# Cross-attention and gated experts in two layers: scores in 64x64 array tiles, normalisation on GpSimd, and one written order per engine

## The chip, the core and the metric

The kernel runs on one core of one Trainium2 chip. A core has five engines that work side by side and meet through semaphores: PE (TensorE, matmul), DVE (VectorE), ACT (ScalarE), POOL (GpSimd) and SP (SyncE, which here only issues DMAs). Each engine takes its instructions strictly in the order of its own program; an instruction that waits for a semaphore holds back all that stand behind it on that engine. The metric is device time of one execution in microseconds, as the median of the runs shown.

## What is computed

The input is 32 sequences of 64 tokens with 128 features (`x`), and a context of the same shape (`ctx_1024`). Four residual steps follow one another:

```python
x = x + _L0_xattn_ref(_layernorm(x), ctx_1024, Wq, Wk, Wv, Wo, bo)  # 16 heads of 8, softmax over 64 context tokens
x = x + _L0_ffn_ref(_layernorm(x), Wg, W1, b1, Wo, bo)   # 8 experts, all computed; gates of the top 2, others 0
x = x + _L1_xattn_ref(ctx_1024, _layernorm(x), Wq)       # one head of 128, causal, key = value
x = x + _L1_ffn_ref(_layernorm(x), W_r, W_k, W_v, mu_r, mu_k)   # token shift, relu squared, sigmoid gate
```

```python
def _layernorm(x, axis=-1, eps=1e-05):
    m = jnp.mean(x, axis=axis, keepdims=True)
    v = jnp.var(x, axis=axis, keepdims=True)
    return (x - m) / jnp.sqrt(v + eps)
```

## The kernel before

The tokens are cut into 8 groups of 256 (four sequences, two tiles of 128 tokens). A group passes through four phases: F (context and query projections), A (16-head attention), B (gated experts) and C (the second layer). Within the kernel every engine has a `stage(name, n, i)` function; a name such as `S`, `T` or `E` is one step, `n` its number within the group and `i` the group.

The order is written by hand, one table per engine, in three parts: a list for steps 0 to 5, one for the loop over steps 6 and 7, and one for steps 8 to 12. An entry `E3+1` is step `E`, number 3, of the group that is one step further behind than its phase says. So at any time an engine works on about four groups: F of one, A of the one before, B of the one before that, C of older ones. `steps` (line 323) walks these tables.

The steps that the change and the prediction touch:

- `F_ag`, `B_ag`, `C_ag`, `C_ag4` are the four layernorms (F, B, C, D). DVE takes the moments (line 610) and aggregates them (618), POOL adds epsilon (427) and raises to the power -0.5 (429), and DVE subtracts the mean and multiplies (line 626, in `F_T`, `B_T`, `C_T`, `C_x4`), in two instructions of 128x128, one per token tile. PE then transposes the result (864).
- `F_q` on ACT (502) copies the transposed queries from PSUM into `qm`, a zeroed buffer in which each quarter of the 128 feature rows has its own place: four instructions of 32 rows. `K` on POOL (441) multiplies the transposed keys of one sequence by a head mask, 4 heads x 64 keys, into `kbd`.
- `S` on PE (941): per sequence two fp32 matmuls, 128 rows deep, 128 columns of `qm`, 256 columns of `kbd`, into PSUM bank `SC + n % 2`. `M` and `S` on DVE (680, 686) take the row maximum and subtract it, `S` on ACT (516) is the exponential, `T` transposes (951), splits into two fp16 parts (521, 691), and `V` on PE (965 to 967) multiplies with the values.
- `R` and `O` on DVE normalise, `O` on PE transposes back, and `O` on ACT (528) puts the four 64x64 quarters in place, because tokens of two sequences lie interleaved there. `Y` is the output projection and the residual.
- `Q0` to `Q11` on DVE are the gate of the experts (`Q0` is line 742), `E0` to `E15` the experts: three fp16 matmuls of 512 columns on PE, a tanh on ACT (`U`), a gated product on DVE (795), a scaling on ACT (552) and an addition on POOL (450, 455).
- `W_...` are the weights, once: SP loads them (354 to 370), DVE subtracts a column from `W1` (`W_adj`, 640), puts the bias there (`W_small`, 656), and only then PE transposes `W1` in eight pieces `W0` to `W7` (899), which ACT and DVE split into fp16 parts. `B_T` of group 0 waits for all eight.

## Time and profile before

| | |
|---|---|
| three runs | 304.47, 305.83, 301.9 us; median 304.47 us |
| span of the profiled execution (first to last instruction) | 299.9 us |
| median less this span | 4.6 us |
| PE busy | 252.1 us (84%) |
| DVE busy | 243.9 us (81%) |
| ACT busy | 216.0 us (72%) |
| POOL busy | 140.5 us (47%) |
| granted TensorE clock | full in the first 37 of 40 slices of the span, about half in the last three (mean 0.962) |
| DMA | 8.50 MB, mean 28 GB/s |

The profiler gives one execution by its span; how the timed runs compare with it is seen from the difference in the table. "Busy" is the time in which at least one instruction of the engine was running; instructions of one engine overlap at their ends, so the distance from one start to the next is what an instruction really costs the engine. The first 47 us are the head (weights, first group), from there the groups follow at an even distance, and the last 30 us are the tail, in which only group 7 is left.

### The profile page before, as it was taken

How to read it: one execution, taken by the hardware profiler on the slowest of the kernel's cores; microseconds unless marked ns; L12 is line 12 of the kernel's file. 1: busy time of each engine (PE TensorE's matmuls, PEld its weight loads, DVE VectorE, ACT ScalarE, POOL GpSimd, SP SyncE). 2: the span in 40 equal slices, each digit the busy share in tenths (PEclk: the TensorE clock that was granted, in tenths of full speed). 3: DMA queues.
4: the chain of work that ended last, by engine and by line, in shares of the span. 5: the costliest groups of instructions: out<-in, count | busy, mean ns of one | idle time of the engine just before them, and what ended most of it. 6: DMA issues, size and time to landing. Idle time of an engine off the chain costs nothing. (4 is left out here: it accounts for less than half of the span.)

```text
span 299.9 us, 6385 instructions
## 1 busy us (share of the span) xinstructions
PE 252.1 (84%) x1628; PEld 162.5 (54%) x1628; DVE 243.9 (81%) x869; ACT 216.0 (72%) x615; POOL 140.5 (47%) x237
## 2 busy tenths in 40 slices
PE   3739777998999989989899989999999979885554
PEld 1518454465567756666465746666676546443231
DVE  4099989989999999999989999999899997663121
ACT  3408756988799969976898679879987985873201
POOL 5301311748464753666068555827473473482010
PEclk9999999999999999999999999999999999999555
DMA  4910100200200030001100110000001000000000
GB/s 137 289 49 0 56 1 2 71 1 2 70 4 1 0 91 1 2 1 47 44 0 0 35 52 0 22 22 13 2 2 37 0 2 12 26 0 19 2 0 17
DMA packets 13887, 8.50 MB, mean 28 GB/s; under 512 B 1144, under 2 KB 12832, under 8 KB 13856
## 3 DMA queue, kind: packets, MB, share of 16 engines
q1 hardware_dynamic: 11248, 6.91, 8.2%
q10 hardware_dynamic: 2608, 1.25, 1.5%
q8 instruction: 12, 0.20, 0.3%
q14 instruction: 19, 0.16, 0.2%
HBM read 7.10 MB, written 1.05 MB: 27 GB/s over the span
## 5 line engine op out<-in xcount | busy, mean ns | idle before, releaser
L455 POOL TENSOR_TENSOR accp<-accp,wg 128x256 f32<-128x256 f32 x96 | 70.5, 735 | 48.3 <-ACT wg L552 44.4
L552 ACT ACTIVATE wg<-gb,comb 128x256 f32<-128x256 f32 x128 | 61.5, 504 | 8.0 <-DVE gb L795 4.0
L795 DVE SCALAR_TENSOR_TENSOR gb<-th,ps 128x256 f32<-128x256 f32 x128 | 52.7, 412 | 9.6 <-ACT th L542 8.5
L542 ACT ACTIVATE th<-ps 128x256 f32<-128x256 f32 x128 | 48.6, 382 | 12.2 <-PE ps L1003 10.6
L1001 PE MATMUL ps<-w1h,xh 128*128 128x512 f16 x128 | 49.0, 382 | 7.0 <-DVE gb L795 6.0
L1003 PE MATMUL ps<-w1h,xl 128*128 128x512 f16 x128 | 48.5, 379 | 0.0
L1002 PE MATMUL ps<-w1l,xh 128*128 128x512 f16 x128 | 48.5, 379 | 0.0
L941 PE MATMUL ps<-kbd,qm 128*128 128x256 f32 x128 | 35.4, 403 | 2.1 <-issue 1.8
L441 POOL TENSOR_TENSOR kbd<-kT,headmask 128x256 f32<-128x256 f32 x32 | 23.1, 736 | 14.8 <-ACT kT L492 14.8
L941 PEld LDWEIGHTS ps<-kbd,qm 128*128 128x128 f32 x128 | 24.0, 201 | 8.4 <-issue 3.4
L1001 PEld LDWEIGHTS ps<-w1h,xh 128*128 128x128 f16 x128 | 12.5, 98 | 20.0 <-DVE gb L795 15.3
L516 ACT ACTIVATE prob<-ssub 128x512 f32<-128x512 f32 x32 | 20.1, 627 | 4.1 <-DVE ssub L686 3.9
L951 PE MATMUL ps<-ident,prob 128*128 128x128 f32 x128 | 19.7, 276 | 3.6 <-DVE pl L691 3.4
L691 DVE TENSOR_TENSOR pl<-ps,ph 128x512 f16<-128x512 f32 x32 | 21.8, 681 | 0.1
L686 DVE TENSOR_TENSOR ssub<-ps,mx 128x512 f32<-128x512 f32 x32 | 21.8, 680 | 0.2
L680 DVE TENSOR_REDUCE mx<-ps 128x8 f32<-128x512 f32 x32 | 21.7, 678 | 0.2
L521 ACT ACTIVATE ph<-ps 128x512 f16<-128x512 f32 x32 | 19.1, 598 | 2.9 <-PE ps L951 2.6
L1003 PEld LDWEIGHTS ps<-w1h,xl 128*128 128x128 f16 x128 | 12.5, 97 | 15.2
L951 PEld LDWEIGHTS ps<-ident,prob 128*128 128x128 f32 x128 | 14.8, 141 | 9.1 <-issue 4.9
L450 POOL TENSOR_TENSOR accp<-wg 128x256 f32<-128x256 f32 x16 | 11.6, 727 | 16.5 <-ACT wg L552 16.2
L528 ACT ACTIVATE oT<-ps 64x64 f32<-64x64 f32 x64 | 13.8, 216 | 3.4 <-PE ps L971 2.1
L427 POOL TENSOR_TENSOR vareC<-mvC,eps_t 128x2 f32<-128x2 f32 x8 | 1.6, 202 | 30.8 <-DVE mvC L618 30.8
(187 smaller groups left out, 599.1 us busy)
## 6 DMA issues: line engine op xcount, KB each, us to landing
cin<-in_ctx SPq DMA_DIRECT2D x8, 128.0 KB, 2.2
xin<-in_x SPq DMA_DIRECT2D x8, 128.0 KB, 2.5
xa<-in_x SPq DMA_DIRECT2D x8, 128.0 KB, 2.6
cinc<-in_ctx SPq DMA_DIRECT2D x8, 128.0 KB, 2.3
out_x<-xout ACTq DMA_DIRECT2D x8, 128.0 KB, 1.9
wof_nat<-in_L_ffn_Wo SPq DMA_DIRECT2D x1, 128.0 KB, 9.4
w_nat<-in_L_xattn_Wk ACTq DMA_DIRECT2D x1, 64.0 KB, 2.5
w_nat<-in_L_xattn_Wq ACTq DMA_DIRECT2D x1, 64.0 KB, 2.9
```

The costliest lines, as they stand in the source:

```text
L441: pool.tensor_tensor(kbd[:, n, :, :], spread(kT[:, bass.ts(n, SEQ)].unsqueeze(1), 1, HPG), headmask[:, :, :], ALU.mult).then_inc(kbd_sb, 1)
L455: pool.tensor_tensor(accp[:, t % 2, :], accp[:, t % 2, :], wg[:, n % GBUF, :], ALU.add).then_inc(acc_pool, 1)
L542: act.activation(th[:, n % GATES, :], ps[:, HB + n % 2, HID:UP], ACT.Tanh, scale=0.5).then_inc(th_sb, 1)
L552: act.activation(wg[:, n % GBUF, :], gb[:, n % GATES, :], ACT.Copy, scale=comb[:, t, e:e + 1]).then_inc(wg_sb, 1)
L686: dve.tensor_tensor(ssub[:, n % 2, :].rearrange("p (h c) -> p h c", c=SEQ), ps[:, SC + n % 2, :].rearrange("p (h c) -> p h c", c=SEQ), spr ...
L691: dve.tensor_tensor(pl[:, n % 2, :, :], ps[:, PT, :].rearrange("p (c t) -> p c t", c=4), ph[:, n % 2, :, :], ALU.subtract).then_inc(p_lo, 1)
L795: dve.scalar_tensor_tensor(gb[:, n % GATES, :], th[:, n % GATES, :], 1.0, ps[:, HB + n % 2, 0:HID], ALU.add, ALU.mult).then_inc(g_sb, 1)
L941: done = pe.matmul(ps[:, SC + n % 2, 256 * g:256 * g + 256], qm[:, n, g, :, :], kbd[:, n, :, :], start=True, stop=True)
L951: done = pe.transpose(ps[:, PT, bass.ts(c, P)], prob[:, n % 2, bass.ts(c, P)], ident[:, :])
L1001: pe.matmul(o, xh[:, bass.ts(t, P)], w1h[:, e, :], start=True, stop=False)
L1002: pe.matmul(o, xh[:, bass.ts(t, P)], w1l[:, e, :], start=False, stop=False)
L1003: pe.matmul(o, xl[:, bass.ts(t, P)], w1h[:, e, :], start=False, stop=True).then_inc(h_ps, 1)
```

## The change

Three things change at once.

**Scores.** The masked query buffer `qm` goes; `qT` holds the transposed queries as they are, by one ACT copy. `kbd` takes 8 heads x 64 keys for each half of the feature rows, so `K` is 512 columns wide. `S` is now one step for two sequences `b`: for each half `r` of the rows a matmul of 64 rows, 64 columns and 512 moving columns, which goes to one quarter of the array, and writes to partitions `64*b` of bank `SC + r`. So the 128 partitions of a unit are 128 tokens in natural order, with 8 heads in the columns, and the copies that brought quarters into place (`O` on ACT) become one. A unit on `M`, `S`, `T`, `V` is now (token tile, half of the heads).

**Normalisation.** `normed` goes from DVE to POOL: POOL makes the negated mean, and after the power adds and multiplies, two instructions of 128x128. The steps `F_T`, `B_T`, `C_T`, `C_x4` go from DVE's table.

**Order.** The three-part tables and the loop go; each engine has one list with all steps of all groups (`E3.5` is `E3` of group 5), in a new order.

```diff
-            for s in range(LOOP_FROM):
-                step(s, first, True)
-            with eng.Fori(LOOP_FROM, GROUPS) as s:
-                step(s, loop, False)
...
+def steps(order, stage):
+    for entry in order:
+        name, _, group = entry.partition(".")
+        n = int(name[1:]) if name[1:].isdigit() else None
+        stage(name[0] if n is not None else name, n, int(group or 0))
...
-        qm = sb("qm", [P, BPG, 2, 2, SEQ])
-        kbd = sb("kbd", [P, BPG, HPG, SEQ])
+        qT = sb("qT", [P, TOK])
+        kbd = sb("kbd", [P, BPG, HPR, SEQ])
...
                     pool.wait_ge(ln_var[ln], at(i, 1, 1))
                     pool.tensor_tensor(vare[ln][:, :], mv[ln][:, :, 1], eps_t[:, :], ALU.add).then_inc(ln_ve[ln], 1)
-                    pool.wait_ge(ln_ve[ln], at(i, 1, 1))
+                    pool.tensor_scalar(nmean[ln][:, :], mv[ln][:, :, 0], -1.0, None, ALU.mult).then_inc(ln_ve[ln], 1)
+                    pool.wait_ge(ln_ve[ln], at(i, 2, 2))
                     pool.tensor_tensor(rstd[ln][:, :], vare[ln][:, :], mhalf[:, :], ALU.pow).then_inc(ln_rstd[ln], 1)
+
+                    pool.wait_ge(ln_rstd[ln], at(i, 1, 1))
+                    wait(pool, xnT_ps[ln], at(i, 1, 0))
+                    for t in range(TILES):
+                        pool.tensor_scalar(xn[ln][:, t, 0:w], src[:, t, 0:w], nmean[ln][:, t:t + 1],
+                                           rstd[ln][:, t:t + 1], ALU.add, ALU.mult).then_inc(xn_sb[ln], 1)
...
                 if name == "F_q":
-                    act.wait_ge(cleared, 3)
-
                     act.wait_ge(qT_ps, at(i, 1, 1))
-                    for g in range(ROWG):
-                        rows = slice(32 * g, 32 * g + 32)
-                        act.activation(qm[rows, :, g % 2, g // 2, :],
-                                       ps[rows, F0, TOK:2 * TOK].rearrange("p (b t) -> p b t", b=BPG),
-                                       ACT.Copy).then_inc(qm_sb, 1)
+                    wait(act, s_ps, at(i, UNITS, 0))
+                    act.activation(qT[:, :], f0[:, TOK:2 * TOK], ACT.Copy).then_inc(qT_sb, 1)
...
                     act.wait_ge(oT_ps, at(i, TILES, n + 1))
-
-
-                    for g in range(2):
-                        for b in range(2):
-                            act.activation(oT[SEQ * g:SEQ * g + SEQ, n % 2, SEQ * b:SEQ * b + SEQ],
-                                           ps[SEQ * b:SEQ * b + SEQ, AO, 384 + SEQ * g:384 + SEQ * g + SEQ],
-                                           ACT.Copy).then_inc(oT_sb, 1)
+                    wait(act, y0_ps, at(i, TILES, n - 1))
+                    act.activation(oT[:, n % 2, :], ps[:, AO, 384:512], ACT.Copy).then_inc(oT_sb, 1)
...
-                def normed(ln, src, w=D):
-                    dve.wait_ge(ln_rstd[ln], at(i, 1, 1))
-
-                    wait(dve, xnT_ps[ln], at(i, 1, 0))
-                    for t in range(TILES):
-                        dve.tensor_scalar(xn[ln][:, t, 0:w], src[:, t, 0:w], mv[ln][:, t, 0:1], rstd[ln][:, t:t + 1],
-                                          ALU.subtract, ALU.mult).then_inc(xn_sb[ln], 1)
...
-                    pe.wait_ge(qm_sb, at(i, ROWG, ROWG))
-                    pe.wait_ge(kbd_sb, at(i, BPG, n + 1))
-
-                    wait(pe, s_sub, at(i, UNITS, n - 1))
-                    for g in range(2):
-                        done = pe.matmul(ps[:, SC + n % 2, 256 * g:256 * g + 256], qm[:, n, g, :, :], kbd[:, n, :, :],
-                                         start=True, stop=True)
-                    done.then_inc(s_ps, 1)
+                    pe.wait_ge(qT_sb, at(i, 1, 1))
+                    pe.wait_ge(kbd_sb, at(i, BPG, 2 * n + 2))
+
+                    wait(pe, s_sub, at(i, UNITS, 2 * n))
+                    for r in range(ROWT):
+                        rows = slice(HALF * r, HALF * r + HALF)
+                        for b in range(2):
+                            done = pe.matmul(ps[SEQ * b:SEQ * b + SEQ, SC + r, :],
+                                             qT[rows, bass.ts(2 * n + b, SEQ)], kbd[rows, 2 * n + b, :, :],
+                                             start=True, stop=True)
+                        done.then_inc(s_ps, 1)
```

Where the order moves work at the head of the program. First SP's queue, from its first instruction (`w1_nat` is `W1`, 2 MB; `cin` and `xin` are context and tokens of group 0, `w_nat` single 64 KB weights). Before:

```order
L354 DMA cin<-in_ctx_1024 128x2x128
L357 DMA xin<-in_x 128x2x128
L361 DMA w_nat<-in_L0_xattn_Wo 128x128
L361 DMA w_nat<-in_L1_xattn_Wq 128x128
L361 DMA w_nat<-in_L1_ffn_W_r 128x128
L361 DMA w_nat<-in_L1_ffn_W_k 128x128
L361 DMA w_nat<-in_L1_ffn_W_v 128x128
L362 DMA bo0<-in_L0_xattn_bo 128x128
L364 DMA w1_nat<-in_L0_ffn_W1 128x32x128
```

and of the change, from the same place (after the first row, six small loads of the weights of the experts and five `w_nat` follow, then this):

```order
L396 DMA bo0<-in_L0_xattn_bo 128x128
L388 DMA cin<-in_ctx_1024 128x2x128
L391 DMA xin<-in_x 128x2x128
L411 DMA cinc<-in_ctx_1024 128x2x128
L408 DMA xa<-in_x 128x2x128 x2
L388 DMA cin<-in_ctx_1024 128x2x128
L391 DMA xin<-in_x 128x2x128
```

`W1` with its six companions has moved ahead of everything else, and group 0's `cin` and `xin` have moved from the first two places to the places 14 and 15; the load of group 1's `xa` (the second of the two in one row) stands ahead of group 1's `cin` and `xin`.

Second DVE's queue, from the first moments on (`statsF` and `mvF` are the moments of layernorm F). Before:

```order
L610 BN_STATS statsF<-xin 128x6 x2
L616 MEMSET spare 128x1
L618 BN_AGGR mvF<-statsF 128x2 x2
L626 TENSOR_SCALAR xnF<-xin,mvF,rstdF 128x128 x2
L633 TENSOR_SCALAR wg_nat<-wg_nat 8x127
L636 MEMSET wg_nat 8x1
L640 TENSOR_TENSOR w1_nat<-w1_nat 128x8x127 x4
L610 BN_STATS statsF<-xin 128x6 x2
```

and of the change:

```order
L639 BN_STATS statsF<-xin 128x6 x2
L646 MEMSET spare 128x1
L648 BN_AGGR mvF<-statsF 128x2 x2
L667 TENSOR_SCALAR omu<-mu 128x2
L671 TENSOR_SCALAR wmix<-wT,omu 128x128
L672 TENSOR_SCALAR wmix<-wT,mu 128x128
L671 TENSOR_SCALAR wmix<-wT,omu 128x128
L672 TENSOR_SCALAR wmix<-wT,mu 128x128
L639 BN_STATS statsF<-xin 128x6 x2
L655 TENSOR_SCALAR wg_nat<-wg_nat 8x127
L658 MEMSET wg_nat 8x1
L662 TENSOR_TENSOR w1_nat<-w1_nat 128x8x127 x4
```

The second pair of moments, which reads group 1's `xin`, has moved from behind the four instructions on `w1_nat` to ahead of them.

Third POOL's queue, from the first layernorm on. Before:

```order
L427 TENSOR_TENSOR vareF<-mvF,eps_t 128x2
L429 TENSOR_TENSOR rstdF<-vareF,mhalf 128x2
L441 TENSOR_TENSOR kbd<-kT,headmask 128x256 x4
L427 TENSOR_TENSOR vareF<-mvF,eps_t 128x2
L429 TENSOR_TENSOR rstdF<-vareF,mhalf 128x2
L435 TENSOR_TENSOR xb<-xa,bo0 128x256
```

and of the change:

```order
L472 TENSOR_TENSOR xb<-xa,bo0 128x256
L457 TENSOR_TENSOR vareF<-mvF,eps_t 128x2
L458 TENSOR_SCALAR nmeanF<-mvF 128x2
L460 TENSOR_TENSOR rstdF<-vareF,mhalf 128x2
L465 TENSOR_SCALAR xnF<-xin,nmeanF,rstdF 128x128 x2
L478 TENSOR_TENSOR kbd<-kT,headmask 128x512 x8
```

The addition of the bias (`xb`), which reads `xa` and `bo0`, has moved to the front of the queue, two instructions of normalisation and one for the mean have come in, and the key masks of groups 0 and 1 (eight, twice as wide) stand ahead of group 1's layernorm.

## Rows read from the trace of the kernel before

**Rows 1.** Windows by stage, all engines (first line: columns).

```profile
core 0: us, PE busy (x) PEld busy (x) DVE busy (x) ACT busy (x) POOL busy (x), PEclk, DMA share, GB/s
134.00:163.00 29.00, 26.73 (x187) 17.29 (x186) 27.43 (x93) 23.59 (x69) 14.83 (x23) 1.00 0.08 24
163.00:192.00 29.00, 26.57 (x183) 17.06 (x181) 27.61 (x101) 23.82 (x69) 17.60 (x29) 1.00 0.08 23
```

**Rows 2.** Line of the gate's first VectorE step, one per group.

```profile
L742 DVE COPY lg<-ps x8: 174/175/175, 47.2 to 249.6; 128x16 f32<-128x16 f32 x8
```

**Rows 3.** Timeline of PE, groups 2 and 3: start, us, instruction.

```profile
113.41 1.02 PE L1037 MATMUL ps<-cx,wT 128*128 128x512 f32 x2
114.27 0.38 PE L976 MATMUL ps<-wT,oT 128*128 128x128 f32 x2
...
120.83 1.03 PE L941 MATMUL ps<-kbd,qm 128*128 128x256 f32 x4
121.70 0.61 PE L1054 MATMUL ps<-v,p1T 128*128 128x128 f32 x4
```

**Rows 4.** Windows of line 626 alone: sum over the span.

```profile
sum 299.90, DVE 28.78; mean DVE 2.88
```

**Rows 5.** Instruction groups by form, ACT.

```profile
L528 ACT ACTIVATE oT<-ps 64x64 f32<-64x64 f32 x64 | 13.8, 216 | 3.4 <-PE ps L971 2.1
...
L502 ACT ACTIVATE qm<-ps 32x256 f32<-32x256 f32 x32 | 11.9, 371 | 0.7 <-PE ps L921 0.2
...
L495 ACT ACTIVATE xnT<-ps 128x256 f32<-128x256 f32 x8 | 3.0, 375 | 0.8 <-PE ps L864 0.8
```

**Rows 6.** Instruction groups by form, POOL.

```profile
L441 POOL TENSOR_TENSOR kbd<-kT,headmask 128x256 f32<-128x256 f32 x32 | 23.1, 736 | 14.8 <-ACT kT L492 14.8
...
L429 POOL TENSOR_TENSOR rstdC<-vareC,mhalf 128x2 f32<-128x2 f32 x8 | 5.6, 701 | 0.6
...
L427 POOL TENSOR_TENSOR vareC<-mvC,eps_t 128x2 f32<-128x2 f32 x8 | 1.6, 202 | 30.8 <-DVE mvC L618 30.8
...
L412 POOL TENSOR_SCALAR_AFFINE_SELECT causal<-causal 128x128 f32<-128x128 f32 x1 | 0.3, 297 | 0.1
```

**Rows 7.** Waits of POOL, longest in total.

```profile
POOL accp L455 <- ACT wg L552: 44.4, 39, 5.8
```

**Rows 8.** Timeline of SP's issues, head of the program.

```profile
0.81 0.42 SPq L354 DMA_DIRECT2D cin<-in_ctx  x1
...
1.80 0.46 SPq L361 DMA_DIRECT2D w_nat<-in_L_xattn_Wo  x1
...
4.85 0.81 SPq L364 DMA_DIRECT2D w_nat<-in_L_ffn_W  x1
5.70 5.58 SPq L365 DMA_DIRECT2D wof_nat<-in_L_ffn_Wo  x1
...
13.53 0.43 SPq L354 DMA_DIRECT2D cin<-in_ctx  x1
```

**Rows 9.** DMA issues: KB each, us from issue to landing.

```profile
xin<-in_x SPq DMA_DIRECT2D x8, 128.0 KB, 2.5
```

**Rows 10.** Timeline of DVE, head of the program.

```profile
15.51 0.27 DVE L633 TENSOR_SCALAR wg_nat<-wg_nat 8x127 f32<-8x127 f32 x1 [8.94 <-DMA wg_nat<-in_L_ffn_Wg]
...
16.95 3.46 DVE L640 TENSOR_TENSOR w_nat<-w_nat 128x1016 f32<-128x1016 f32 x3
20.33 0.48 DVE L610 BATCH_NORM_STATS2 statsF<-xin 128x6 f32<-128x128 f32 x2
...
21.70 0.20 DVE L656 COPY w_nat<-ps 128x32 f32<-128x32 f32 x1
...
28.43 1.30 DVE L674 TENSOR_TENSOR vxl<-ps,vxh 64x128 f16<-64x128 f32 x4
```

**Rows 11.** Windows, all engines, from the last weight step to the first gate.

```profile
22.00:47.20 25.20, 19.91 (x155) 15.55 (x156) 23.64 (x59) 17.61 (x43) 6.79 (x12) 1.00 0.06 17
```

**Rows 12.** Chain that ended last, in order of time.

```profile
275.25 0.36 DVE xnC L626
```

More of the change, by code:

```diff
@@ L16 @@
 PAIRS = HEADS // 2
-ROWG = 4
-HPG = HEADS // ROWG
+ROWT = 2
+HPR = HEADS // ROWT
+PPR = PAIRS // ROWT
+HALF = P // ROWT
 EXPERTS, HID = 8, 256
@@ L175, in build @@
         rstd = {n: sb("rstd" + n, [P, TILES]) for n in LN}
+        nmean = {n: sb("nmean" + n, [P, TILES]) for n in LN}
         xn = {n: sb("xn" + n, [P, TILES, D]) for n in LN}
@@ L323, in wait @@
                 eng.wait_ge(s, value)
-        def steps(eng, order, stage):
-            first, loop, last = order
-            def step(s, stages, some):
-                for entry in stages:
-                    name, _, lag = entry.partition("+")
-                    behind = PHASES.index(PHASE.get(name[0], name[0])) + int(lag or 0)
-                    once = name[0] == "W"
-                    if (not 0 <= s - behind < (1 if once else GROUPS)) if some else once:
-                        continue
-                    n = int(name[1:]) if name[1:].isdigit() else None
-                    stage(name[0] if n is not None else name, n, s - behind if behind else s)
-            for s in range(LOOP_FROM):
-                step(s, first, True)
-            with eng.Fori(LOOP_FROM, GROUPS) as s:
-                step(s, loop, False)
-            for s in range(GROUPS, GROUPS + len(PHASES) - 1 + LAG):
-                step(s, last, True)
         @block.sync
@@ L456, in stage @@
                                                ALU.add).then_inc(acc_pool, 1)
-            steps(pool, POOL_ORDER, stage)
+            steps(POOL_ORDER, stage)
         @block.scalar
@@ L589, in stage @@
                     act.activation(kact[:, :], krelu[:, :], ACT.Square).then_inc(kact_sb, 1)
-            steps(act, ACT_ORDER, stage)
+            steps(ACT_ORDER, stage)
         @block.vector
@@ L667, in stage @@
                     aggregated("F")
-                if name == "F_T":
-                    normed("F", xin)
                 if name == "F_v":
@@ L1072, in stage @@
                     done.then_inc(uT_ps, 1)
-            steps(pe, PE_ORDER, stage)
+            steps(PE_ORDER, stage)
     return nc
```

259 lines of the change are left out of this document (148 added, 111 removed).

## The prediction, written before the change ran

> **What bounds the kernel now.** I read the windows by stage first, because the averages of the page mix head, groups and tail. The first step of the experts' gate, which each group runs once, comes at 47.2 us for group 0 and at 249.6 us for group 7 [rows 2]. That cuts the span into a head of 47.2 us, seven equal distances of (249.6 - 47.2) / 7 = 28.9 us, and a tail of 50.3 us. In a middle window DVE is busy 27.4 to 27.6 of 29 us (95%), PE 26.6 to 26.7 (92%), ACT 23.6 to 23.8, POOL 14.8 to 17.6 [rows 1]. So DVE sets the pace, PE stands close behind it, and a change pays no more than the distance to PE unless PE gets lighter as well. In the head, DVE waits for a weight until 15.5 us and starts the last weight step at 21.70 [rows 10]; from 22.0 to the gate it is busy 23.6 of 25.2 us [rows 11]. So the first gate stands a fixed load of DVE behind that weight step. Both levers, the pace and the head, have to be priced.
>
> **The pace: DVE.** The normalisation (line 626) takes 28.8 us of DVE in the whole span [rows 4], 3.6 per group. DVE's load falls to 27.5 - 3.6 = 23.9 us per group. This is certain, since the instructions are gone.
>
> **The pace: ACT.** The four copies of 371 ns for the queries become one of 375, the eight of 216 for `oT` two between 216 and 375 [rows 5]: 4 x 0.371 + 8 x 0.216 = 3.2 us become about 1.0, and ACT falls to about 21.5 us. It was not the bound; this buys nothing by itself.
>
> **The pace: POOL.** `kbd` takes 736 ns for 256 columns [rows 6], so four of 512 take 5.6 to 5.9 us where four took 2.9. Per layernorm a mean (about 0.20, as its neighbour of two columns, 202 ns) and two instructions of 128x128 come in. No row shows that operation on POOL; the nearest is the select of 128x128 at 297 ns, the upper end half of the 736 of a 256-column product, the lower end the 202 of two columns. I take 0.30. Four layernorms: 4 x (0.2 + 0.6) = 3.2 us. POOL rises from about 16.5 to 16.5 + 2.9 + 3.2 = 22.6 us per group, with 20.4 to 23.4 as ends. Each layernorm also gets later: DVE's two halves took 0.36 us on the final chain [rows 12], POOL's two take 0.6 and the mean 0.2, about 0.5 us more; the order has other work between, so in the middle I put it at nothing, and in the tail, where nothing covers it, at twice 0.5.
>
> **The pace: PE.** This decides. A score matmul of before, 256 fp32 columns, leaves two records, and four records stand 120.83 to 121.70, 0.22 us each; a 512-column one has two records in 113.41 to 114.27, 0.43 each [rows 3]. Two sequences cost 8 x 0.22 = 1.73 us before. Now they cost four matmuls of 512 columns on quarters of the array, eight records of 0.43. No row shows two matmuls in the array at once, so I bound it: all four at once, two records deep, 0.86 us; one behind the other, 8 x 0.43 = 3.44. All rows show PE's records in program order, the two of a matmul one after the other. If that order holds for starts as well, the first record of a matmul can run beside the second of the one before it and no earlier: five slots, 5 x 0.43 = 2.15 us. I take that. Leaving and re-entering quarter mode I price at the pipeline's tail twice: the four records show 1.03 us of which the next matmul saw 0.87 [rows 3], so 0.16 x 2 = 0.32 per step. One step costs 2.47 us instead of 1.73, two per group 1.5 us more; the ends are -1.1 (all at once) and +4.1 (none). PE goes to about 26.65 + 1.5 = 28.1 us by busy time, less about 1 us of tails that were only shown because PE waited for DVE: 27.1. PE is then the bound, and in the order as it is I give it 96%: 28.3 us per group against 28.9, 27.5 to 29 as ends.
>
> The Trainium skill, page "TensorE: Matmul & The Clock Gate", section "Part 3: Packing small matmuls", says that matmuls on different tiles overlap but keep program order in start and end; by that the five slots stand. Its page "TensorEngine Tiling (Array Packing)", section "Key Properties", says that tiles run independently and that a change of mode drains the engine; by the first half the faster rival below would hold, by the second the 0.32 us. No row of before shows any of it.
>
> **The head.** Here the order costs. SP issued `W1` at 4.85 us, sat 5.58 us in the issue behind it, and reached the next group's loads at 13.53 [rows 8]: 8.7 us for the seven loads, with which SP now begins at 0.81. The six weights and `bo0` took 1.80 to 4.85, 3.05 us. So `cin` of group 0 goes out at 0.8 + 8.7 + 3.0 = 12.5 instead of 0.81, `xin` at 13.0, `xa` at 14.0, and landing takes 2.5 us [rows 9]. POOL's queue now begins with `xb`, which needs `xa` (16.5): done at 17.2, then variance, mean, power and two normalisations, 0.2 + 0.2 + 0.7 + 0.6 [rows 6] with gaps: 19.0. Only then may SP overwrite `xin`; group 1's lands at 21.5. DVE has its moments ahead of the work on `W1`, so that work, 15.51 to 20.33 before [rows 10], runs 22.0 to 26.8, then come 1.3 us of values, which stood behind it before, and the last weight step at 28.2 instead of 21.70: 6.5 us later, while `W1` itself has long landed. DVE's load from there to the gate is about 1.5 us lighter (the values, and three normalisations of 0.6, have left; a value step and two moments have come in), but behind `W1` a longer chain POOL, PE, ACT waits. I put the gate at 53.5, +6.3, with +4 and +9 as ends. About 1 us comes back, since by then group 2's projections are done that stood behind the gate before.
>
> **Sum.** 53.5 + 7 x 28.3 - 1.0 + (50.3 + 1.0) = 301.9 us of span against 299.9. The median of the runs lies 4.6 us above that span, so about 306 us; I say 305 against 304.47, since the pace has more room below than above while DVE and ACT are lighter. That is no change.
>
> **Rivals.**
> - *All four quarters at once.* If a quarter starts whenever it is free, a step takes 0.86 + 0.32 and some 0.2 of issue, 1.4 us, and PE falls to 26.65 - 0.7 - 1 = 25 us, just above DVE's 23.9; at 95% the pace is 26.3. 53.5 + 184.1 - 1 + 51.3 = 287.9, or 292 us. For it: the quarters share neither rows nor banks across `r`. Against it: two records per matmul, and every row in order.
> - *The quarters run one behind another* (the change doesn't do what it says; the slower side). A step takes 3.44 + 0.32 = 3.76 us, a group 4.1 more than before: 26.65 + 4.1 - 1 = 29.7 us, at 97% 30.7. 53.5 + 214.9 - 1 + 51.3 = 318.7, or 323 us. It is slower from the point at which a step takes over 2.9 us. For it: no row shows overlap. Against it: the program addresses four separate quarters and two banks.
> - *POOL sets the pace.* It stood 44.4 us before single additions alone, waiting for ACT's `wg` [rows 7], at 16.5 us of load per group. With 22.6 only 6 us are left for such waits, half of the 12 of before; ACT in turn may run only four products ahead of POOL. If about 7 of them stay, the pace is 29.7: 53.5 + 207.9 - 1 + 51.3 = 311.7, or 316 us. Against it: the order was newly written for this load, and POOL's waits had slack.
>
> **How the numbers follow.** Five slots 0.42, all at once 0.30, one behind another 0.12, POOL 0.11, and 0.05 that the head is not late (group 0 then starts some 6 us sooner, 300 us). 2% is about what a measurement of this kernel can tell from no change: 298.4 and 310.6. All at once gives faster at 0.85 (0.26), five slots 0.15 (0.06), the last case some 0.02: 0.34. Slower: 0.12 + 0.09 + 0.07 = 0.28. The rest, 0.38, is no change. The range goes from the middle of the faster rival, 291, to 318, above POOL's case, and leaves out the serial one; the forecast's own range is 298 to 312.
>
> **What would show it.** Line 952: four matmuls whose records span 2.1 us (five slots), 0.9 (all at once) or 3.4. Line 626 gone from DVE, with DVE near 24 us per group and PE above it. `xnF`, `xnB` on POOL near 0.3 us, `kbd` near 1.45. The gate's first step at 53 to 54 us, DVE waiting until about 21.5 for the `xin` of group 1. The prediction is wrong if the distance of the gates is far from 28.3, or the first gate at 47.

## The result, and the profile after

The changed kernel takes 309.82 us (median of four runs, 309.09 to 311.08) against 304.64 us (four runs, 301.9 to 305.83): ratio 1.0189, 95% interval 1.0122 to 1.0257. So it is slower by about 5 us, just under the 2% that I called the bound, with an interval that reaches past it. The profiled execution spans 307.9 us against 299.9. An execution's time lies 1.7 to 2.0 us above its span wherever both are listed, so the execution profiled before took about 301.9 us and was the quickest of its four: 8 us between the two profiles are 5 between the medians. Medians and ratios below leave out executions over 1.5% above the quickest of their kernel (eight of old_head's twelve, the profiled one among them, and two of two_quarters' four).

The forecast was 305 us in a range of 291 to 318, so the range holds the time. The sum behind it doesn't hold: each of its three terms was off, by 5 to 8 us, and they nearly cancel; the 4.6 us from span to median were 1.9. That the time lies where I put it is in good part luck.

| | before | forecast | after |
|---|---|---|---|
| first gate (head) | 47.2 | 53.5 | 61.1 |
| first to last gate | 202.4 (28.9 a group) | 197.1 (28.3 a group, less 1.0) | 190.7 (27.2 a group) |
| last gate to end (tail) | 50.3 | 51.3 | 56.0 |
| span | 299.9 | 301.9 | 307.9 |

The gate's first VectorE step in the changed kernel, by its tile (duration min, median, max in ns, then first and last start), answers [rows 2]:

```profile
L755 DVE COPY lg<-ps x8: 165/174/175, 61.1 to 251.9; 128x16 f32<-128x16 f32 x8
```

The distances between the gates aren't even, which the mean hid: 25.3, 28.9, 30.6, 31.8, 31.9, 28.8, 25.2 us before, 24.6, 26.0, 27.3, 30.8, 27.4, 28.9, 25.8 after. With all four phases at work before, a group cost 31 to 32 us, not 29. The windows of three of these distances after (columns as in [rows 1]):

```profile
core 0: us, PE busy (x) PEld busy (x) DVE busy (x) ACT busy (x) POOL busy (x), PEclk, DMA share, GB/s
111.67:138.96 27.29, 25.12 (x190) 15.66 (x190) 23.86 (x91) 22.67 (x63) 21.53 (x35) 1.00 0.09 26
138.96:169.73 30.77, 28.35 (x207) 18.02 (x206) 26.86 (x105) 24.84 (x70) 24.80 (x44) 1.00 0.08 22
169.73:197.11 27.38, 25.75 (x193) 15.45 (x192) 24.48 (x92) 22.09 (x62) 22.04 (x37) 1.00 0.09 26
```

and the last line of the same view over all seven distances, first before, then after:

```profile
sum 202.36, PE 187.78 PEld 122.54 DVE 189.25 ACT 171.00 POOL 112.92; mean PE 26.83 PEld 17.51 DVE 27.04 ACT 24.43 POOL 16.13
...
sum 190.74, PE 173.44 PEld 104.09 DVE 167.55 ACT 155.18 POOL 145.19; mean PE 24.78 PEld 14.87 DVE 23.94 ACT 22.17 POOL 20.74
```

In the three windows PE is busy 92 to 94%, DVE 87 to 89%, POOL 79 to 81%; over all seven distances PE is busy 91% and DVE 88%; before, they were at 93 and 94%. PE stands ahead of DVE now, as forecast, but by little, and it got lighter, not heavier. The reason is in the score steps: a look at two instants of one step (line 952; count, duration min, median, max in ns, first and last start), then the timeline of PE there (start, us, instruction):

```profile
L952 PE MATMUL ps<-kbd,qT x4: 640/640/640, 64.3 to 64.3; 64*64 64x512 f32 x4
...
L952 PE MATMUL ps<-kbd,qT x8: 589/614/640, 64.3 to 64.8; 64*64 64x512 f32 x8
...
64.27 1.09 PE L952 MATMUL ps<-kbd,qT 64*64 64x512 f32 x8
65.32 0.19 PE L978 MATMUL ps<-vxh,ph 128*128 128x36 f16 x1
```

Four records start together at 64.3 us, the four others half a microsecond later (the last at 64.8), and the next instruction starts 1.05 us after the first. So all four quarters run at once, two records deep: the first rival's step. Of the entry and the exit, 0.32 us in my sum, about 0.2 us are to be seen (1.05 less two records of 0.43).

What the added work costs, as groups of instructions (busy us, mean ns, idle before), against [rows 4] and [rows 6]:

```profile
L478 POOL TENSOR_TENSOR kbd<-kT,headmask 128x512 f32<-128x512 f32 x32 | 39.9, 1268 | 13.1 <-PE ps L952 13.1
...
L465 POOL TENSOR_SCALAR xnF<-xin,nmeanF,rstdF 128x128 f32<-128x128 f32 x16 | 7.0, 448 | 0.8
```

The mask of 512 columns takes 1.27 us (I had 1.4 to 1.47), a normalisation half 0.45 us (I had 0.30).

The head. SP's issues, as in [rows 8]:

```profile
0.85 0.83 SPq L398 DMA_DIRECT2D w_nat<-in_L_ffn_W  x1
1.74 5.89 SPq L399 DMA_DIRECT2D wof_nat<-in_L_ffn_Wo  x1
...
12.74 0.43 SPq L388 DMA_DIRECT2D cin<-in_ctx  x1
13.22 0.47 SPq L391 DMA_DIRECT2D xin<-in_x  x1
...
20.43 0.37 SPq L391 DMA_DIRECT2D xin<-in_x  x1
```

and DVE from its first moments to the last weight step, against [rows 10], with two of POOL's key masks of the same time:

```profile
16.30 0.49 DVE L639 BATCH_NORM_STATS2 statsF<-xin 128x6 f32<-128x128 f32 x2 [13.73 <-DMA xin<-in_x]
...
22.48 0.49 DVE L639 BATCH_NORM_STATS2 statsF<-xin 128x6 f32<-128x128 f32 x2 [3.94 <-DMA xin<-in_x]
22.88 1.26 DVE L655 TENSOR_SCALAR wg_nat<-wg_nat 8x127 f32<-8x127 f32 x1
24.19 2.18 DVE L662 TENSOR_TENSOR w_nat<-w_nat 128x1016 f32<-128x1016 f32 x1
...
30.98 0.22 DVE L678 COPY w_nat<-ps 128x32 f32<-128x32 f32 x1
...
22.81 1.26 POOL L478 TENSOR_TENSOR kbd<-kT,headmask 128x512 f32<-128x512 f32 x1
...
24.03 1.27 POOL L478 TENSOR_TENSOR kbd<-kT,headmask 128x512 f32<-128x512 f32 x1
```

The loads come as forecast (`cin` issued at 12.74, forecast 12.5; group 1's `xin` read at 22.48, forecast 21.5). Then two instructions of DVE are stretched while POOL multiplies (more at the end), so the last weight step is at 30.98, forecast 28.2. From there to the gate:

```profile
31.00:61.10 30.10, 23.54 (x177) 16.77 (x178) 23.64 (x62) 15.96 (x35) 13.98 (x26) 0.83 0.09 28
```

DVE's busy time is that of [rows 11], 23.64 us, but the stretch is 4.9 us longer: all of it is waiting. A part of this goes with TensorE's granted clock, 0.83 here and 1.00 in [rows 11]: old_order_flat, a control below that keeps the order of before, had 0.85 from its last weight step to its gate and took 27.1 us for it, where the kernel before took 25.5 (21.70 to 47.2).

```profile
22.30:49.36 27.06, 21.70 (x155) 17.02 (x156) 24.01 (x64) 17.84 (x43) 6.80 (x12) 0.85 0.05 16
```

### The profile page after: what moved, and what is told of

Same layout as the page of the kernel before. It is cut to its first block and busy times, and to the rows that moved or that the text cites. A ratio compares the mean times of both kernels' runs of the same rounds, so it can differ in the third digit from the quotient of the medians.

```text
span 307.9 us, 6064 instructions
## 1 busy us (share of the span) xinstructions
PE 242.9 (79%) x1628; PEld 145.8 (47%) x1628; DVE 222.9 (72%) x796; ACT 199.9 (65%) x543; POOL 191.3 (62%) x331
## 3 DMA queue, kind: packets, MB, share of 16 engines
HBM read 7.10 MB, written 1.05 MB: 26 GB/s over the span
## 5 line engine op out<-in xcount | busy, mean ns | idle before, releaser
L582 ACT ACTIVATE wg<-gb,comb 128x256 f32<-128x256 f32 x128 | 61.0, 504 | 11.7 <-POOL accp L487 2.9
L808 DVE SCALAR_TENSOR_TENSOR gb<-th,ps 128x256 f32<-128x256 f32 x128 | 51.9, 413 | 13.7 <-ACT th L572 11.6
L572 ACT ACTIVATE th<-ps 128x256 f32<-128x256 f32 x128 | 47.6, 380 | 14.0 <-PE ps L1019 12.1
L478 POOL TENSOR_TENSOR kbd<-kT,headmask 128x512 f32<-128x512 f32 x32 | 39.9, 1268 | 13.1 <-PE ps L952 13.1
L963 PE MATMUL ps<-ident,prob 128*128 128x128 f32 x128 | 20.8, 288 | 2.8 <-DVE pl L711 1.9
L1017 PEld LDWEIGHTS ps<-w1h,xh 128*128 128x128 f16 x128 | 12.8, 100 | 17.5 <-DVE gb L808 13.1
L952 PE MATMUL ps<-kbd,qT 64*64 64x512 f32 x128 | 19.2, 673 | 1.5 <-DVE ssub L706 1.5
L1019 PEld LDWEIGHTS ps<-w1h,xl 128*128 128x128 f16 x128 | 12.5, 98 | 15.1
L963 PEld LDWEIGHTS ps<-ident,prob 128*128 128x128 f32 x128 | 15.6, 147 | 6.8 <-ACT prob L550 3.1
L639 DVE BATCH_NORM_STATS2 statsF<-xin 128x6 f32<-128x128 f32 x16 | 3.8, 282 | 18.0 <-DMA xin<-in_x 17.9
L472 POOL TENSOR_TENSOR xb<-xa,bo 128x256 f32<-128x256 f32 x8 | 5.8, 730 | 14.3 <-DMA xa<-in_x 13.0
L1018 PEld LDWEIGHTS ps<-w1l,xh 128*128 128x128 f16 x128 | 12.5, 98 | 4.2
```

The source lines that it names most:

```text
L478: pool.tensor_tensor(kbd[:, n, :, :], spread(kT[:, bass.ts(n, SEQ)].unsqueeze(1), 1, HPR), headmask[:, :, :], ALU.mult).then_inc(kbd_sb, 1)
L572: act.activation(th[:, n % GATES, :], ps[:, HB + n % 2, HID:UP], ACT.Tanh, scale=0.5).then_inc(th_sb, 1)
L582: act.activation(wg[:, n % GBUF, :], gb[:, n % GATES, :], ACT.Copy, scale=comb[:, t, e:e + 1]).then_inc(wg_sb, 1)
L808: dve.scalar_tensor_tensor(gb[:, n % GATES, :], th[:, n % GATES, :], 1.0, ps[:, HB + n % 2, 0:HID], ALU.add, ALU.mult).then_inc(g_sb, 1)
L963: done = pe.transpose(ps[:, PT, bass.ts(c, P)], prob[:, n % 2, bass.ts(c, P)], ident[:, :])
L1017: pe.matmul(o, xh[:, bass.ts(t, P)], w1h[:, e, :], start=True, stop=False)
```

## Experiments

Each kernel's eight gates (gate 1 is group 0's, gate 8 group 7's) were read from its trace. "End" is everything behind gate 7: the distance to gate 8 and the tail together, since old_head_tail below shows that an order can move time from one to the other. Times in us; ratios are to runs of the kernel before on the same chip.

| kernel | median | ratio (95%) | first gate | gate 1 to 7 | end | span |
|---|---|---|---|---|---|---|
| before | 304.64 | | 47.2 | 177.2 | 75.5 | 299.9 |
| after | 309.82 | 1.0189 (1.0122 to 1.0257) | 61.1 | 164.9 | 81.8 | 307.9 |
| old_order_flat | 301.29 | 0.9959 (0.9913 to 1.0004) | 49.4 | 174.7 | 75.1 | 299.2 |
| old_order_norm | 312.78 | 1.0344 (1.0261 to 1.0427) | 49.3 | 181.3 | 81.2 | 311.7 |
| old_order_scores | 321.08 | 1.0580 (1.0515 to 1.0645) | 52.7 | 192.5 | 76.0 | 321.2 |
| old_order_both | 316.41 | 1.0442 (1.0392 to 1.0491) | 51.9 | 182.0 | 80.7 | 314.6 |
| head_sp | 307.42 | 1.0109 (1.0074 to 1.0143) | 54.1 | 166.2 | 83.0 | 303.2 |
| head_all | 306.96 | 1.0101 (1.0060 to 1.0142) | 55.8 | 165.4 | 84.6 | 305.8 |
| two_quarters | 317.6 | | 61.5 | 169.3 | 84.6 | 315.3 |
| tail_fix | 314.05 | 1.0273 (1.0216 to 1.0330) | 60.4 | 166.9 | 85.2 | 312.5 |
| dve_load | 322.61 | 1.0603 (1.0539 to 1.0666) | 61.8 | 175.0 | 85.4 | 322.2 |
| old_head | 305.4 | 1.0032 (0.9976 to 1.0088) | | | | |
| old_head_tail | 310.33 | 1.0224 (1.0174 to 1.0274) | 55.4 | 166.5 | 85.9 | 307.8 |
| norm_on_dve | 336.19 | 1.1124 (1.1072 to 1.1177) | 64.3 | 185.5 | 83.5 | 333.3 |

The columns on the right are of one profiled execution each. Programs that run the same steps in head or end differ there by 1 to 3 us (the end of after, head_sp, head_all and two_quarters: 81.8 to 84.6), so only larger differences are read. These differences roughly go with TensorE's granted clock, in the mean 0.90, 0.87, 0.83 and 0.85 over these four ends. In the head it was 1.00 before, 0.90 in old_order_flat and 0.92 after; against old_order_flat the changed kernel's first gate is late by 11.7 us, not 13.9.

The theory behind the first four runs: the operations make the pace, and the new order only makes head and tail late. Its rival: the operations gain nothing without the order.

**old_order_flat**, the control: the old order without its loop.

```diff
-            for s in range(LOOP_FROM):
-                step(s, first, True)
-            with eng.Fori(LOOP_FROM, GROUPS) as s:
-                step(s, loop, False)
...
+            for entry in order:
+                name, _, group = entry.partition(".")
```

> The kernel before, its order kept step by step, but written out for all groups instead of a loop over groups 2 and 3 of the tables (steps 6 and 7). Theory 1, that what the loop costs is nothing and only the operations and the order count: 304 to 305 us, first gate at 47, gates 28.9 us apart. Rival, that the longer program costs or the loop cost something: more than 2 us to either side.

Measured: 301.29 us against 302.55 on the same chip, and the interval reaches 1; the first gate comes at 49.4, not 47. The loop makes no difference that can be told here.

**old_order_norm**: normalisation on POOL alone, order of before.

```diff
+                    for t in range(TILES):
+                        pool.tensor_scalar(xn[ln][:, t, 0:w], src[:, t, 0:w], nmean[ln][:, t:t + 1],
+                                           rstd[ln][:, t:t + 1], ALU.add, ALU.mult).then_inc(xn_sb[ln], 1)
...
-                if name == "F_T":
-                    normed("F", xin)
```

> The kernel before with its order written out, and the normalisation alone moved from DVE to POOL (the steps F_T, B_T, C_T, C_x4 leave DVE; the scores as before). Theory 1, that the operations make the pace: DVE falls to 24 us per group, PE stays at 26.6 and becomes the bound, gates about 27.8 us apart, first gate near 47, tail 51 to 52, so 292 span and about 297 us. Rival, that only the new order brings the pace, or that POOL in the old order becomes late: gates 28.9 apart or more, 305 us or above.

Measured: 312.78 us, slower; the theory's 297 is far off. Gate 1 to 7 takes 6.5 us more than in the control, the end 6.1 us more. DVE's busy time between gates 1 and 7 fell from 164.8 us in the control to 150.9 (2.3 per group, not the 3.6 of the prediction), and the kernel lost by it. Where, the waits of PE show: the transposes of the experts' sum come late (these two waits are 1.9 and 0.9 us in the control), and POOL's additions have layernorms of some 2.2 us between them where they had 1.0 (us in total, times, longest; weight loads, PEld, and matmuls, PE, pause at the same time, so the two lines are not to be added):

```profile
PEld ps L1035 <- issue: 9.9, 5, 3.2
...
PE ps L1035 <- POOL accp L493: 9.5, 7, 2.8
```

**old_order_scores**: scores alone, normalisation on DVE, order of before.

```diff
-                    wait(pe, s_sub, at(i, UNITS, n - 1))
-                    for g in range(2):
-                        done = pe.matmul(ps[:, SC + n % 2, 256 * g:256 * g + 256], qm[:, n, g, :, :], kbd[:, n, :, :],
+                    wait(pe, s_sub, at(i, UNITS, 2 * n))
+                    for r in range(ROWT):
```

In PE's list the two new steps stand where S0 and S2 stood, in POOL's K3 stands directly behind K2.

> The scores alone in 64x64 tiles with all their copies as in the changed kernel, normalisation on DVE, order of before (S0 at the place of S0, S1 at that of S2, K3 directly behind K2). Theory 1: PE falls by 1.4 us per group, but DVE keeps its 27.5 and stays the bound, so gates 28.5 to 28.9 apart and 302 to 305 us. Rival, that PE was the bound: gates 27.5 apart, 295 us.

Measured: 321.08 us, gate 1 to 7 longer by 17.7 us. The trace names a wait that I hadn't listed in the prediction. A step of before wrote one bank of scores and could go as soon as that bank was read; a step now writes both, and can't start until DVE has subtracted both units. Waits of PE before the score step in old_order_scores (us in total, times, longest):

```profile
PEld ps L960 <- issue: 18.0, 13, 2.8
...
PE ps L960 <- DVE ssub L714: 13.8, 8, 2.5
```

and in the changed kernel:

```profile
PE ps L952 <- DVE ssub L706: 1.5, 2, 0.8
```

The kernel before has no wait for DVE's subtraction at this step. So PE's matmuls wait 13.8 us for it with the new step in the old order, 10.1 of them between gates 1 and 7, and 1.5 us in the new order. That is more than half of the 17.7 us; the rest wasn't taken apart (TensorE's granted clock was 0.97 between these gates, 1.00 in the control). What in the new order does it wasn't tested: the two steps of a group stand no farther apart there (5 to 13 us) than here (5 to 15).

**old_order_both**: both operations, order of before (the edit is the sum of the two above).

> Both changes of operations, in the order of before (S0 at the place of S0, S1 at that of S2, K3 behind K2, the four normalising steps gone from DVE). Theory 1, that operations make the pace and the new order makes the late head and the late tail: first gate 46 to 49, gates 26.5 to 27.3 apart, tail 51 to 53, span about 286 to 290, 290 to 295 us, faster than both kernels. Rival, that the pace of 27.3 needs the new order: gates 28.5 apart or more, 301 us or more.

Measured: 316.41 us instead of 290 to 295. Theory 1 falls. Gate 1 to 7 takes 182.0 us here and 164.9 us with the new order: the operations alone cost 7.3 us in this stretch against the control, and the order gives 17.1 us back. (TensorE's granted clock was 0.97 over this stretch and 1.00 in the changed kernel; by an estimate from these two, at most 0.03 x 182 = 5.5 of the 17.1 us are the clock's.) PE waits 8.2 us for DVE's subtraction here. The first gate, expected at 46 to 49, comes at 51.9, and the end is long (80.7) as in old_order_norm, where old_order_flat and old_order_scores, with the normalisation on DVE, have 75.1 and 76.0.

**head_sp**: the changed kernel with SP's first entries in about the old order.

```diff
-    W_w1.0 W_sq.0 F_ctx.0 C_ln.0 A_x.0 A_x.1 F_ctx.1 C_ln.1 ...
+    F_ctx.0 W_sq.0 A_x.0 W_w1.0 F_ctx.1 C_ln.0 A_x.1 C_ln.1 ...
```

> The changed kernel with SP's first eight entries as near to before as its waits allow: cin and xin of group 0, the six small weights, xa of group 0, then W1 with its companions, then group 1's cin and xin. Theory 1, that W1 ahead of everything makes most of the late head: group 0's scores at 13 us instead of 24.25, DVE's work on W1 from 17 instead of 22.9, the last weight step at 25.5 instead of 30.98, first gate at 55 instead of 61.1, about 304 us. Rival, that the order of PE and DVE behind it (W1's pieces ahead of group 0's second score step, group 0's values and probabilities one behind another) makes the gate late: gate at 59 or more, 308 us.

Measured: 307.42 us, where the theory had 304 and the rival 308. The first gate comes at 54.1 (expected 55), 7.0 us earlier; the last weight step at 24.28 (expected 25.5):

```profile
16.77 0.17 DVE L667 TENSOR_SCALAR omu<-mu 128x2 f32<-128x2 f32 x1 [11.99 <-DMA mu<-in_L_ffn_mu_k]
...
24.28 0.21 DVE L678 COPY w_nat<-ps 128x32 f32<-128x32 f32 x1
```

The profiled span falls by 4.7 us (the middle and the end took 1.2 us more each here, and the profiled execution was the quickest of ten), the ratio to before from 1.0189 to 1.0109, which is 2.4 us. So about a third of the 7.0 us reaches the time.

**head_all**: also DVE's moments of group 1 behind the work on `W1`, and POOL's `xb` behind group 0's masks.

```diff
-    F_ln.0 F_ag.0 W_sq.0 F_ln.1 W_adj.0 F_v.0 ...
+    F_ln.0 F_ag.0 W_sq.0 W_adj.0 F_ln.1 F_v.0 ...
-    A_x.0 F_ag.0 K0.0 K1.0 K2.0 K3.0 ...
+    F_ag.0 K0.0 K1.0 K2.0 K3.0 A_x.0 ...
```

> As head_sp, and also DVE's moments of group 1 behind the work on W1, and POOL's xb behind group 0's key masks, as before. Theory 1: DVE works on W1 from 15.5, last weight step at 22 to 23, first gate at 51 to 53, about 300 us. Rival: no earlier than head_sp, since group 0's chain through POOL and PE sets the gate and not DVE's work on W1.

Measured: 306.96 us, no earlier than head_sp (first gate at 55.8, expected 51 to 53); the rival's time, but not its reason. As the row of head_sp above shows, DVE waits 12 us for `mu`, a load behind `W1` which `W_sq` needs, and `W_sq` stands ahead of the work on `W1` in the new order in both kernels; here the wait is 12.5 us. Moving the moments changed nothing that can be told.

**two_quarters**: both halves of the scores from the first 64 rows (heads 8 to 15 get the scores of heads 0 to 7).

```diff
-                        rows = slice(HALF * r, HALF * r + HALF)
+                        rows = slice(0, HALF)
```

> The changed kernel, in which both halves r of the scores are computed from the first 64 feature rows, so the four matmuls of a step fall on two quarters of the array instead of four (heads 8 to 15 get the scores of heads 0 to 7). Theory 1, that quarters run side by side and that PE makes the middle's pace: a step takes 1.9 us instead of 1.05, PE rises by 1.7 us per group, gates 28.3 to 29 apart instead of 27.26, 317 to 322 us. Rival, that the order's other waits make the pace and PE has room: the step is longer but the gates stay within 0.3 us, 309 to 312 us. Rival 2, that the records overlap by depth and not by place: a step stays at 1.05.

Measured: 317.04 and 318.17 us, at the lower end of what was expected. A step takes 1.93 us, as expected, and the distance from gate 1 to 7 grows by 4.3 us, 0.7 per group, where 1.0 to 1.7 was expected:

```profile
64.61 1.93 PE L952 MATMUL ps<-kbd,qT 64*64 64x512 f32 x8
...
113.88:142.24 28.36, 26.80 (x190) 16.25 (x190) 23.90 (x90) 23.40 (x65) 22.02 (x35) 1.00 0.09 25
```

PE is at 94% here. So place on the array decides what overlaps, not depth in the queue (rival 2 falls), and of 1.7 us more on PE per group less than half shows: the order holds some slack for PE.

**tail_fix**: entries moved in the last two groups.

```diff
-    ... E14.6 C_ag4.5 E15.6 E1.7 E2.7 E3.7 C_ag.6 ...   (POOL)
+    ... E14.6 E15.6 C_ag4.5 E1.7 C_ag.6 E2.7 E3.7 ...
-    ... C_x4.6 G1.7 C_kr.6 H1.7 C_v.6 ...   (PE; the same one group earlier)
+    ... G1.7 C_x4.6 H1.7 C_kr.6 C_v.6 ...
```

> The changed kernel with four entries moved in the last two groups: on POOL the last addition of the experts (E15) ahead of the layernorm before it in the list (C_ag4 of the group ahead), on PE its transposes and output (G1, H1) ahead of the steps C_x4 and C_kr, on ACT likewise, on DVE H1, C_ln and C_ag of group 6 ahead of E3 of group 7. Theory 1, that the tail is late because group 6's last layer starts 6.8 us behind the last gate where it was 3.0 before: moments of group 6 at 3.5 behind the gate, tail 52.5 instead of 56.0, about 306 us. Rival, that POOL's longer layernorms make the tail long by themselves: tail 55 or more, 309 us.

Measured: 314.05 us, slower, tail 59.3. Group 6's moments came at 5.8 us behind the last gate instead of 3.5 (6.9 in the changed kernel), and group 6's output at 33.5 us, where the changed kernel has 32.7. Group 7's last layer stands behind that output on PE: its moments come 2.7 us earlier than in the changed kernel (28.0 us behind the gate, not 30.7), its transposes 1.0 us later (34.7, not 33.7). TensorE's granted clock in the tail was 0.78, in the changed kernel 0.85. The rival's tail of 55 or more holds, its 309 us doesn't, and its reason isn't shown by this run.

**dve_load**: two more instructions of 128x128 on DVE in each layernorm, into a buffer that nobody reads.

```diff
                     wait(dve, xn_sb[ln], at(i, TILES, 0))
+                    for t in range(TILES):
+                        dve.tensor_scalar(extra[:, t, :], {"F": xin, "B": x1, "C": x2, "D": x3}[ln][:, t, :], 1.0, 1.0,
+                                          ALU.mult, ALU.add)
```

> The changed kernel, in which DVE does, besides all else, two instructions of 128x128 in each of the four layernorms (the layernorm's source times 1 plus 1 into a buffer that nobody reads), ahead of the aggregation: about the load that the normalisation was. Theory 1, that taking this load from DVE was needed for the pace of 27.3: DVE rises from 24.3 to 27 or 28 us per group and becomes the bound, gates 28.3 or more apart, 316 us or more. Rival, that PE and the order make the pace and DVE had room: gates at most 27.8 apart, 311 to 314 us.

Measured: 322.61 us, gates 28.8 apart, as theory 1 had it. A window of one distance:

```profile
116.42:144.95 28.53, 26.00 (x189) 15.24 (x189) 27.13 (x96) 22.77 (x65) 21.97 (x35) 1.00 0.09 25
```


DVE is at 95% there. From gate 1 to 7 its busy time is 2.7 us per group above the changed kernel's, and a group costs 1.7 us more; in two_quarters PE had 1.3 us per group more and a group cost 0.7 more. So the kernel pays a little more than half of what is added to either engine: neither is its only bound. The two instructions stand ahead of the aggregation, so they also make each layernorm later, and this run can't tell that from the load.

**old_head** and **old_head_tail**: the changed operations; the lists begin with the old order's steps 0 to 2, and in the second end with its steps 10 to 12.

```diff
-    W_qkv.0 W_sq.0 F_ctx.0 F_k.0 F_T.0 ... S0.1 O1.0 Y1.0 F_ctx.2 ...
+    F_ctx.0 W_qkv.0 F_k.0 F_T.0 W_sq.0 ... S0.1 O1.0 Y1.0 C_ctx.0 F_v.1 F_ctx.2 ...
```

> The changed kernel's operations, with each engine's list begun by the old order's steps 0 to 2 (up to group 0's attention, before the first gate; 36 of PE's 419 entries, 40 of DVE's 531) and followed by what is left of the new order. Theory 1, that the late head is the order's and is kept to the end: first gate at 50 to 52 instead of 61.1, gates 27.3 apart, tail 56 to 57, span 298 to 300, about 302 us, 7 us less than the changed kernel. Rival, that group 1 and 2 are the later for it and the second gate comes where it was: gates 28.5 apart on the mean, 308 us.

> As old_head, and the old order's steps 10 to 12 at the end (from E14 of group 6, some 50 entries of PE), the new order in between. Theory 1, that the long tail is the order's place for group 6's last layer and not POOL's normalisation: tail 52 to 53 as in old_order_both instead of 56, about 298 us, faster than both kernels. Rival, that the tail only moves to the gates ahead of it (the last gate comes later by what the tail gets shorter): 301 to 303 us.

Measured: 305.4 us (302.73 to 305.88) and 310.33 us instead of 302 and 298. old_head is level with the kernel before (0.9976 to 1.0088): of all that was tried in the new order, the old start of the lists alone gives most of the loss back. How much is uncertain, since its twelve executions scatter from 302.73 to 310.44 us. In old_head_tail the head is the old one up to group 0's attention only; the first gate, at 55.4, comes 5.7 us before the changed kernel's and 3.5 behind old_order_both's. The tail did become 53.3, about as expected, but the last gate came later by more than that (first and last start of the gate's step):

```profile
L751 DVE COPY lg<-ps x8: 164/175/176, 55.4 to 254.5; 128x16 f32<-128x16 f32 x8
```

The distance of the last two gates is 32.7 us where the changed kernel has 25.8. The end is 85.9 us against 81.8. This is the rival's case in kind, though not in time (301 to 303 us): the old end moves the time from the tail to the distance ahead of it.

**norm_on_dve**: normalisation alone back on DVE in the new order.

```diff
+                if name == "F_T":
+                    normed("F", xin)
+                if name == "B_T":
+                    normed("B", x1, D - 1)
...
-    F_ag.1 R0.0 O0.0 ...
+    F_ag.1 R0.0 F_T.1 O0.0 ...
```

> The changed kernel with the normalisation alone back on DVE (as before: subtract and multiply, two instructions of 128x128); each of the 32 steps F_T, B_T, C_T, C_x4 stands in DVE's list where the trace of the changed kernel shows POOL's power done, all else is the new order. Theory 1, that the move to POOL is needed for the pace of 27.3: DVE goes from 24.3 to 28 us per group, gates 28.3 to 29 apart, tail 1 us shorter, 316 to 321 us. Rival, that in this order POOL's 2.2 us a layernorm hold as much as DVE's load did: gates at most 27.5 apart and 306 to 311 us.

Measured: 336.19 us, far above the 316 to 321. It isn't DVE's load, as a window shows:

```profile
120.00:150.00 30.00, 26.42 (x194) 16.06 (x194) 27.47 (x99) 23.71 (x66) 17.59 (x24) 1.00 0.08 23
```

DVE is at 92% there and below 86% in the two windows of 30 us behind it. The gates come 23.6 to 38.8 us apart. The steps stand where POOL's power had ended in another execution, and any of them that is late may hold all of DVE, which no run shows. The direction is theory 1's, the size says nothing on the load: inconclusive.

None of these kernels beats the kernel before by more than its interval.

## Why the prediction was right, and why its sum wasn't

**What bounds the kernel: half right.** DVE was the busier engine before, 27.0 us per distance beside PE's 26.8, and PE is after. But a lighter DVE alone did not shorten a group in the old order (old_order_norm), and in the new one added load on either engine costs a little more than half of itself (dve_load, two_quarters). The step "seven equal distances" was wrong: a group costs 32 us in the middle and 25 at the ends, and the windows of 29 us that I read lay in two of the middle ones.

**Scores on PE: the step that failed.** "The first record of a matmul can run beside the second of the one before it and no earlier: five slots, 5 x 0.43 = 2.15 us." A step takes 1.05 us to the next instruction, not 2.47. I took program order in rows of full-size matmuls, which share the whole array, as a rule for matmuls that don't. The Trainium skill, page "TensorEngine Tiling (Array Packing)", section "Key Properties", says that tiles run independently, which the rows bear out. The Trainium skill, page "TensorE: Matmul & The Clock Gate", section "Part 3: Packing small matmuls", has starts and ends in program order, and in the same place each further tile about 4 ns behind the one before it. So my five slots did not follow from it, and the four first starts at 64.3 us agree with the page and not with me. The rival "all four quarters at once" had the step, 0.86 us and 0.2 of issue. It put PE at 25 us per group (24.8 over the seven distances) and the pace at 26.3; the pace is 27.2, since PE is busy 91% of it and not 95%. Its head and tail were those of the forecast, so its 292 us failed with them.

**DVE, ACT: right, DVE by two errors.** DVE is at 23.9 us per group, as forecast, but it came from 27.0 and not 27.5, and fell by 3.1 and not by the 3.6 that I called certain; over the whole span its busy time fell by 21.0 us, not 28.8. ACT is at 22.2 (forecast 21.5).

**POOL: sizes off, sum near.** The masks were dearer in my sum than they are, the normalisation cheaper; 22.6 us forecast, 20.7 measured over the seven distances (16.1 before). "In the middle I put it at nothing" was wrong for the old order, where the move alone costs 6.5 us between gates 1 and 7; for the new one no run shows it.

**A wait that I didn't name.** A tiled step fills both banks at once, so PE waits for DVE's two subtractions. The change's diff shows it (`2 * n` instead of `n - 1`); I priced the four matmuls and not the wait ahead of them. PE's matmuls wait 1.5 us for them over the span in the new order, not at all before, and 13.8 us with the new step in the old order.

**The head: right in kind, too small.** W1 ahead of the loads makes 7.0 us of it (head_sp), and my 6.5 us up to the last weight step was for this. The steps that failed are two. The work on `W1` itself took 6.8 us (22.88 to 29.67) instead of 4.8, since two of its instructions are held while POOL's masks run. And "DVE's load from there to the gate is about 1.5 us lighter", with 25.3 us for this stretch: it isn't lighter (23.64 us in both), and it takes 30.1 us, because DVE waits 6.5 us in it. Its longest waits there (us in total, times, longest):

```profile
DVE rden L719 <- PE ps L980: 1.8, 2, 1.0
DVE x L735 <- PE ps L989: 1.8, 1, 1.8
```

What lies ahead of the second one reads in POOL's timeline like this:

```profile
38.37 4.94 POOL L478 TENSOR_TENSOR kbd<-kT,headmask 128x512 f32<-128x512 f32 x4 [13.08 <-PE ps L952]
44.02 0.20 POOL L457 TENSOR_TENSOR vareF<-mvF,eps_t 128x2 f32<-128x2 f32 x1 [0.71 <-DVE mvF L648]
```

and on PE and DVE:

```profile
46.29 0.63 PE L873 MATMUL ps<-ident,xnF 128*128 128x128 f32 x2
46.84 1.09 PE L963 MATMUL ps<-ident,prob 128*128 128x128 f32 x4
47.71 0.64 PE L989 MATMUL ps<-wT,oT 128*128 128x128 f32 x2
...
48.45 0.29 DVE L735 TENSOR_TENSOR x<-ps,xb 128x128 f32<-128x128 f32 x1 [1.77 <-PE ps L989]
```

POOL's masks of group 1 wait 13.1 us for group 0's second score step, and group 1's layernorm stands behind the masks. PE's transpose of it stands ahead of group 0's own output (line 989), and DVE waits for that. The rows show this order; no run took it apart, and it accounts for 1.8 of the 6.5 us at most. TensorE's granted clock fell meanwhile: in windows of 2 us it is 1.00 from 40 to 42, 0.60 from 42 to 44 and 0.50 (1.2 GHz) from 44 to 48, after TensorE had been busy 0.44 and 0.68 us in the first two. It was 0.52 again from 56 to 58, where a score step took 1.99 us (57.16) and not 1.09 as at 64.27.

**The tail: right in kind, too small.** "Twice 0.5" was for the last two layernorms. From the moments ready to PE's transposes, group 7's third took 1.47 us before (274.18 to 275.65) and 2.2 after (283.36 to 285.58), its fourth 1.47 and 1.9; that is 1.2 us, about as forecast. Elsewhere POOL's layernorms stand in the way of additions:

```profile
275.02 0.19 POOL L457 TENSOR_TENSOR vareD<-mvD,eps_t 128x2 f32<-128x2 f32 x1 [0.52 <-DVE mvD L648]
...
276.31 0.88 POOL L465 TENSOR_SCALAR xnD<-x,nmeanD,rstdD 128x128 f32<-128x128 f32 x2
277.15 0.72 POOL L492 TENSOR_TENSOR accp<-accp,wg 128x256 f32<-128x256 f32 x1
```

The last addition of the experts starts at 277.15, 1.8 us after its product (ACT's scaling ended at 275.37), because group 6's layernorm has POOL. Counted from gate 7 on, the end is 6.1 us longer with the normalisation on POOL in the old order (81.2 against 75.1) and 4.7 longer beside the scores (80.7 against 76.0). The scores alone change nothing there. That the 6.3 us which the changed kernel loses there are the same price is not shown, for its order differs too: group 6's third layernorm has its moments 6.9 us behind the last gate, where it had them at 3.0 before. tail_fix shows that moving the one addition forward isn't the cure.

**The order: not weighed at all.** I priced operations and took the order as something that reaches 96% of its bound. old_order_both shows what it is worth: the same operations take 182.0 us between gates 1 and 7 in the old order and 164.9 in the new (of the difference at most 5.5 us by the estimate above are the clock's). In the head the new order costs: old_head, with the old start, is level with the kernel before.

**From span to median.** "The median of the runs lies 4.6 us above that span" set a median beside the profile of the quickest execution. After, the median lies 1.9 us above the span; this term was 2.7 us too large and brought the sum that much nearer to the time.

## What to carry to other kernels

Price head, pace and tail apart, and check the distances one by one before taking their mean: here a head late by 13.9 us and an end late by 6 us hid a middle that gained 12. An operation that is moved or made coarser also changes what waits for what (a step over two banks, a layernorm between additions), and an order tuned for the old sizes can lose more by it than the engine's load wins. Ask of a row whether it shows the resource that the new form uses: rows of matmuls over the whole array said nothing on matmuls over quarters.

## What the runs showed of the hardware that I had not expected

Four fp32 matmuls of 64x64 on different quarters start together and take 1.05 us to the next instruction with their 512 columns, eight records of 0.43 us of streaming; on two quarters the same four take 1.86 us (64.61 to 66.47).

DVE is held by POOL on work from SBUF, while POOL's masks keep their 1.27 us. `wg_nat`, 0.27 us before, started at 22.88 us and took 1.26, ending 0.07 us behind POOL's mask (22.81 to 24.07); the next, 1.2 us elsewhere, started at 24.19 and ended at 26.37, 1.07 us behind the end of the following mask (25.30). The gate's `ls` of 16 columns went from 206 to 392 ns in the mean, which fits. The Trainium skill, page "Trainium Architecture — The Big Picture", section "What this means for kernel authors", says that these two engines share a port under an exclusive lock; these rows agree.
